# A graph-network kernel on one core: biases, source placing, weighing, drain order and empty slots rearranged

## The chip, the cores and the metric

The kernel runs on one NeuronCore of a Trainium2 chip. The metric is the device time of one execution, in microseconds (us). The engines are PE (TensorE, matrix products), DVE (VectorE), ACT (ScalarE), POOL (GpSimd) and SP (SyncE, which here only issues transfers). They run their own instruction streams and meet only at semaphores.

## The reference, cut to what matters

3125 nodes of 256 features, 50000 edges sorted by `dst`, eight edge types. Two graph layers stand in a residual frame:

```python
def _rgcn_conv(x, W, Wroot, b, src, dst, etype):      # run twice, ReLU between
    seg = dst * R + etype
    sums = segment_sum(x[src], seg); cnt = segment_sum(1, seg)
    mean = (sums / max(cnt, 1)).reshape(N, R, -1)
    return x @ Wroot + b + einsum('nrd,rde->ne', mean, W)

h = relu(layernorm(x));  x = x + rgcn2(relu(rgcn1(h)))
h = relu(layernorm(x))
# attention layer, 4 heads, grouped by src
xw = h @ W; e = exp(leaky_relu((xw @ Wl.T)[src] + (xw @ Wr.T)[dst]))
out = elu(segment_sum(e * xw[dst], src) / segment_sum(e, src) + b)
x = x + out
```

## The kernel before, in words

Nodes lie in 25 tiles of 128 rows; `xb` holds the residual and `acc` the running layer output, one row of a tile in each SBUF partition. Edges are sorted by tile of their target and cut into 416 chunks of 128 slots, which are handled in 104 groups of four. A chunk belongs to one tile. Some slots are empty: 416 x 128 is 53248, and there are 50000 edges. With these inputs the tiles fill 403 chunks by `dst` and 404 by `src`, so the last 13 and the last 12 chunks have no edge at all. An empty slot has row number 0 in `o.idx` and a lane number that matches nothing in `o.loc`, so its row is fetched and adds nothing.

**Stage 0** (to about 380 us): DVE normalises x (L804 to L815), finds which tile each edge goes to, ranks the tiles (L853), gives each edge its place by 25 scans and 25 predicated copies (`place_all`, L912), and then, with ACT and PE, turns the places into per-slot lists: 100 histogram blocks (L1013) and 60 permutation blocks (L942 to L949). The first 160 columns of the edge list go another way: POOL scatters them through DRAM with 160 indirect transfers (L362), which start when DVE has set `scatter_ready`, and loads the result back into `slot_i` (L366, `slots_in`). Beside this PE multiplies the 25 tiles by the eight relation weights and SP stores the products in `y_dram[0]`. `finish_order(by_dst, 0)` joins both ways, writes `dst_idx` and raises `idx_done`. Ahead of it DVE adds `bias1` to all of `acc` (L1041) and `bias2` to all of `xb` (L1046), 25 instructions each.

**Pass 1** (layer 1): POOL issues 416 indirect gathers (`gather`, L375), four per group; the ring `rows` has room for four groups, so the gathers of group g wait for the sums of group g - 4. PE sums the rows of each slot into its node by a product with a weighted one-hot matrix (L516), and DVE adds the sums to the tile in `acc` (L1060). The loop over slots s is written out by hand on each engine: `DUE[k]` is the group with which the tile of rank k is complete, and from slot `T1[k] = DUE[k] + 4` ACT copies that tile from `acc` into `feed` (L741), PE turns it (L396), ACT applies ReLU (L715), and PE makes the four pieces of its layer-2 product, one a slot (L407), and its root product (L401), which DVE adds to `xb` (L1119). SP stores the pieces in `y_dram[1]`. `order_by_src(s)` puts the ordering by `src` into the same slots: two tiles of `find_members` a slot from slot 3 on, then from slot `COUNT_AT` = 41 on one `scan` (L906) and one `take` (L910) a slot.

**Pass 2** (layer 2) gathers from `y_dram[1]` when all of it is stored. It sums into `xb`, normalises each finished tile, multiplies it by the attention weights and stores the table `attention_rows`; PE, ACT and DVE run the 104 permutation blocks of the order by `src` beside it. Near its end `finish_order(by_src, 1)` runs on DVE.

**Pass 3** (attention) gathers rows of that table into `arows` (tile name `cols`). For each group DVE makes the scores (L1172, L1177), ACT the exponentials (L776), DVE one product of 128 x 1024 that weighs the four chunks (`weigh`, L1184), PE the sums of 260 columns (L618), DVE four additions to `acc` (L1060), each of which waits for the one before. Finished tiles are normalised (L1198 to L1211) and stored.

## Time and profile before

| | |
|---|---|
| median of 3 runs | 2115.02 us (2113.36 to 2118.24) |
| the profiled execution, its own time | 2108.57 us |
| its span on the core | 2106.6 us |
| mean granted TensorE clock | 0.90 |
| busy share: PE, DVE, ACT, POOL | 80%, 73%, 42%, 68% |

The profiled execution lies 6.45 us under the median; 1.97 us lie outside its span. All positions in us below count from the span's start. An issue of POOL is busy time of POOL; what it moves lands later. A bracket at the end of a timeline row gives the idle time of that engine before the instruction and what ended it.

### The profile page before, as it was taken

What the parts mean: (1) busy time and instruction counts of PE and PEld (TensorE: products, weight loads), DVE (VectorE), ACT (ScalarE), POOL (GpSimd) and SP (SyncE); (2) the same over time, 40 slices, a digit from 0 to 9 for tenths busy, and PEclk for the clock granted to TensorE, in tenths of its full rate; (3) what the DMA queues carried; (4) which work ended last, traced back from release to release, by engine and by line L of the source; (5) the groups of instructions that cost most, each with busy time, mean ns of one, the idle gap of its engine ahead of it and who ended that gap; (6) DMA issues with size and microseconds to landing.
All of it is one profiled execution on the core that took longest, in us unless ns stands there. A gap on an engine that the chain in (4) does not pass through costs nothing.

```text
span 2106.6 us, 32265 instructions
## 1 busy us (share of the span) xinstructions
PE 1683.6 (80%) x7565; PEld 1089.5 (52%) x7565; DVE 1542.9 (73%) x4520; ACT 886.1 (42%) x2388; POOL 1438.6 (68%) x1416
## 2 busy tenths in 40 slices
PE   6999995688877788887777777777578878877885
PEld 3466553455544455554444444444356655656663
DVE  8999777765567764545888888888557777776775
ACT  2322664345434444544555555555322222232221
POOL 0177775677766667764777777777477777777773
PEclk9999998799989999999999999999777688677767
DMA  6333222255544555563333333333411111111113
GB/s 195 119 91 93 60 57 70 74 145 159 153 132 124 137 140 151 147 135 103 107 106 107 106 108 107 108 106 106 54 29 32 32 32 35 31 32 31 35 32 22
DMA packets 104146, 191.56 MB, mean 91 GB/s; under 512 B 33441, under 2 KB 45058, under 8 KB 103986
## 3 DMA queue, kind: packets, MB, share of 16 engines
q0 software_dynamic: 58432, 124.09, 26.3%
q1 hardware_dynamic: 45554, 65.61, 8.8%
q8 instruction: 66, 1.08, 0.2%
q14 instruction: 94, 0.77, 0.1%
HBM read 132.63 MB, written 56.79 MB: 90 GB/s over the span
## 4 chain that ended last, share of the span: by engine, by line
POOL 28%; PE 15%; issue 10%; DMA 8%; DVE 2%; ACT 1%; DVEq 0%; ACTq 0%; POOLq 0%; SPq 0%
POOL cols L375 19%; POOL rows L375 9%; PE bank L516 6%; DMA rows<-y_rows,dst_idx 6%; PE bank L407 3%; PE turn L443 1%; PE turn L441 1%; DMA cols<-attention_rows,src_idx 1%; PE turn L407 1%; DVE acc L1060 0%; ACT hot L725 0%; PE turn L401 0%; PE turn L506 0%; DVE cols L1184 0%; PE bank L396 0%
## 5 line engine op out<-in xcount | busy, mean ns | idle before, releaser
L375 POOL DMA_INDIRECT rows<-y_rows,dst_idx x832 | 802.6, 965 | 338.0 <-issue 223.1
L516 PE MATMUL bank<-rows,hot 128*128 128x256 f32 x1664 | 488.6, 411 | 177.4 <-DMA rows<-y_rows,dst_idx 122.0
L375 POOL DMA_INDIRECT cols<-attention_rows,src_idx x416 | 433.6, 1042 | 148.9 <-issue 124.6
L516 PEld LDWEIGHTS bank<-rows,hot 128*128 128x128 f32 x1664 | 287.8, 195 | 373.6 <-DMA rows<-y_rows,dst_idx 126.9
L1060 DVE TENSOR_TENSOR acc<-bank,acc 128x256 f32 (+1 forms) x832 | 354.1, 426 | 153.1 <-DVE acc L1060 65.1
L618 PE MATMUL bank<-cols,hot 128*128 128x260 f32 x832 | 320.9, 538 | 114.3 <-DVE acc L1060 114.2
L407 PE MATMUL bank<-w_sb,hT 128*128 128x512 f32 x700 | 338.3, 614 | 0.1
L362 POOL DMA_INDIRECT slots<-scatter_list x160 | 199.8, 1249 | 151.0 <-issue 151.0
L618 PEld LDWEIGHTS bank<-cols,hot 128*128 128x128 f32 x832 | 196.4, 261 | 199.1 <-DVE cols L1184 124.6
L441 PE MATMUL turn<-cols 125*128 125x416 f16 x656 | 226.8, 346 | 25.6 <-ACT cols L669 25.4
L669 ACT ACTIVATE cols<-cols,src_hi 125x128 f16<-125x128 f16 x416 | 154.6, 562 | 183.2 <-DVE cols L942 183.1
L443 PE MATMUL turn<-cols 125*128 125x416 f16 x656 | 226.5, 345 | 0.0
L1060 DVE TENSOR_TENSOR xb<-bank,xb 128x256 f32 x416 | 175.3, 421 | 66.9 <-DVE xb L1060 20.8
L407 PEld LDWEIGHTS bank<-w_sb,hT 128*128 128x128 f32 x700 | 125.6, 194 | 103.9 <-issue 102.3
L719 ACT ACTIVATE hots<-turn 128x512 f16<-128x512 f16 x104 | 62.1, 597 | 254.1 <-PE turn L506 254.1
L673 ACT ACTIVATE cols<-cols,src_lo 125x128 f16<-125x128 f16 x416 | 152.3, 559 | 0.0
L626 PEld LDWEIGHTS bank<-el_tab,hots 128*128 128x128 f32 x832 | 135.2, 236 | 28.3 <-issue 19.2
L776 ACT ACTIVATE cols<-zbuf 128x16 f32<-128x16 f32 x104 | 22.4, 216 | 294.1 <-DVE zbuf L1177 230.0
L725 ACT ACTIVATE hot<-hots,weight 128x128 f32<-128x128 f16 x416 | 134.7, 399 | 0.0
L626 PE MATMUL bank<-el_tab,hots 128*128 x832 | 127.2, 276 | 5.9 <-ACT hots L782 5.7
L1184 DVE TENSOR_TENSOR cols<-cols 128x1024 f32<-128x1024 f32 x104 | 127.3, 1224 | 0.6 <-ACT cols L776 0.6
L945 DVE TENSOR_SCALAR cols<-iota,src_chunk 125x416 f16<-125x416 f16 x416 | 117.6, 343 | 0.0
(189 smaller groups left out, 2016.4 us busy)
## 6 DMA issues: line engine op xcount, KB each, us to landing
y_rows<-ystage SPq DMA_DIRECT2D x200, 256.0 KB
rows<-y_rows,dst_idx POOLq DMA_INDIRECT x832, 2.8
cols<-attention_rows,src_idx POOLq DMA_INDIRECT x416, 2.5
w_sb<-in_L_gnn_W SPq DMA_DIRECT2D x4, 1024.0 KB, 10.1
out<-rows SPq DMA_DIRECT2D x24, 128.0 KB, 1.8
slots<-scatter_list POOLq DMA_INDIRECT x160
xb<-in_x SPq DMA_DIRECT2D x1, 2432.0 KB
attention_rows<-tabst SPq DMA_DIRECT2D x25, 34.0 KB, 2.2
```

The source lines that it names most:

```text
L362: pool.indirect_dma_start(out=slots_dram, out_offset=bass.IndirectOffsetOnAxis(ap=scatter_list[:, c, 0:1], axis=0), in_=scatter_list[:, c, ...
L375: pool.indirect_dma_start(out=ring[:, s, :], out_offset=None, in_=table, in_offset=bass.IndirectOffsetOnAxis(ap=o.idx[:, c:c + 1], axis=0) ...
L407: last = pe.matmul(ps[:, :], hT[:, place, k * P:(k + 1) * P], w_sb[:, k, n * 512:(n + 1) * 512], start=(k == 0), stop=(k == KH - 1))
L441: pe.matmul(perm_ps[0][:, 0:CHUNKS], lanes_hi[:, b, :, u], wide[:, 4 * b + u, :], start=False, stop=False, skip_group_check=True)
L443: last = pe.matmul(perm_ps[1][:, 0:CHUNKS], lanes_lo[:, b, :, u], wide[:, 4 * b + u, :], start=False, stop=False, skip_group_check=True)
L516: last = pe.matmul(sum_ps[p % 3][:, v * D:(v + 1) * D], hot[:, s, :], rows[:, s, :], start=True, stop=True)
L618: pe.matmul(bank[u][:, 0:AW], hot[:, r, :], arhs[:, r, :], start=True, stop=True).then_inc(summed3, 1)
L626: last = pe.matmul(bank[4 + g % 2][:, u * HEADS:(u + 1) * HEADS], hotT[:, g % 2, u * P:(u + 1) * P], el_tab[:, node_tile(ids[u], HEADS)], ...
L669: last = act.activation(lanes_hi[:, b, :, u], lanes[:, b, :, u], ACT.Copy, scale=o.hi[:, bass.ds(4 * g + u, 1)])
L673: last = act.activation(lanes_lo[:, b, :, u], lanes[:, b, :, u], ACT.Copy, scale=o.lo[:, bass.ds(4 * g + u, 1)])
L725: last = act.activation(hot[:, ring_slot(g, u), :], hot16[:, g % 4, :, u], ACT.Copy, scale=weight[:, 4 * g + u:4 * g + u + 1])
L1060: dve.tensor_tensor(to, source, to, ALU.add).then_inc(added, 1)
```

## The change

- `bias1` is no longer added to `acc` in stage 0. The copy of a finished tile into `feed` moves from ACT (L741) to DVE, which adds `bias1` on the way; it is done at the end of DVE's slot T1[k] - 1.
- `bias2` is added to `xb` by POOL: five instructions of five tiles (128 x 1280) each, after the normalisation and ahead of the scatter. DVE waits for them only ahead of pass 1.
- `find_members` by `src` takes one tile a slot instead of two; a scan and its take stand in two slots instead of one, from slot 42 to slot 91.
- `weigh` becomes four products of 128 x 256, one ahead of each of the four additions of the slot, and PE waits for each by itself.
- The last two tiles of pass 1 have T1 of 106 and 110 instead of 104 and 108.
- An empty slot in lane p gets row number p instead of 0; for that `is_equal` and one more instruction of 128 x 416 stand ahead of `idx_done` in `finish_order`.

```diff
-    T1 = [d + 4 for d in DUE]
+    T1 = [d + 4 for d in DUE[:-2]] + [DUE[-1] + 2, DUE[-1] + 6]
...
+            pool.wait_ge(b_in, 48)
+            pool.wait_ge(normed, TILES)
+            for n in range(5):
+                part = xb[:, n * 5 * D:(n + 1) * 5 * D].rearrange("p (t d) -> p t d", d=D)
+                last = pool.tensor_tensor(part, part, bias2[:, :].unsqueeze(1).broadcast_to([P, 5, D]), ALU.add)
+            last.then_inc(xb_biased, 1)
             pool.wait_ge(slots_zeroed, 16)
             pool.wait_ge(scatter_ready, 1)
...
-            gather(2, by_src, tab_dram, arows, rhs_done, 1)
+            gather(2, by_src, tab_dram, arows, rhs_done, 4)
...
-                    pe.wait_ge(rhs_done, g + 1)
                     pe.wait_ge(hot3_w, g + 1)
                     for u in range(4):
+                        pe.wait_ge(rhs_done, 4 * g + u + 1)
                         at_least(pe, added3, 4 * (g - 1) + u + 1)
...
-                k = tile_at(T1, s)
-                if k is not None:
-                    t = ranked_tile(ACTE, by_dst, k)
-                    act.wait_ge(added1, min(4 * DUE[k], CHUNKS))
-                    act.wait_ge(turned, TILES + k - 4)
-                    act.activation(feed[:, k % 5, :], acc[:, node_tile(t)], ACT.Copy).then_inc(fed, 1)
...
+                link(dve.tensor_scalar(empty[:, :], slot2_i[:, :], 0.0, None, ALU.is_equal))
+                link(dve.scalar_tensor_tensor(out=o.idx[:, :], in0=empty[:, :], scalar=lane_no[:, 0:1],
+                                              in1=o.idx[:, :], op0=ALU.mult, op1=ALU.add))
                 dve.nop().then_inc(idx_done, 1)
-                link(dve.tensor_scalar(empty[:, :], slot2_i[:, :], 0.0, None, ALU.is_equal))
...
-            def bias_tile(i, q):
-                t = 5 * i + q
-                dve.wait_ge(root_out, t + 1)
-                at_tile = acc[:, node_tile(t)]
-                dve.tensor_tensor(at_tile, at_tile, bias1[:, :], ALU.add)
-            turns(dve, bias_tile, TILES, 5)
-            with dve.Fori(0, TILES // 5) as i:
-                for q in range(5):
-                    at_tile = xb[:, node_tile(5 * i + q)]
-                    dve.tensor_tensor(at_tile, at_tile, bias2[:, :], ALU.add)
...
+            PLACE_AT = COUNT_AT + 1
...
-                elif COUNT_AT < s <= COUNT_AT + TILES:
-                    link(scan(by_src, s - COUNT_AT - 1))
-                    link(take(by_src, s - COUNT_AT - 1))
+                elif PLACE_AT <= s < PLACE_AT + 2 * TILES:
+                    k = (s - PLACE_AT) // 2
+                    link(scan(by_src, k) if (s - PLACE_AT) % 2 == 0 else take(by_src, k))
...
+                k = tile_at(T1, s + 1)
+                if k is not None:
+                    t = ranked_tile(DVE, by_dst, k)
+                    if k == 0:
+                        dve.wait_ge(wg2_done, 1)
+                    dve.wait_ge(added1, min(4 * DUE[k], CHUNKS))
+                    dve.wait_ge(turned, TILES + k - 4)
+                    dve.tensor_tensor(feed[:, k % 5, :], acc[:, node_tile(t)], bias1[:, :], ALU.add).then_inc(fed, 1)
...
-            def weigh(g):
-                a = 4 * (g % 4)
-                shape = [P, 4, HEADS, OD]
+            def weigh(g, u):
+                r = ring_slot(g, u)
+                shape = [P, HEADS, OD]
                 dve.wait_ge(e_done, g + 1)
...
-                g = s - 3
-                if 0 <= g < GROUPS:
-                    weigh(g)
                 g = s - 5
                 if 0 <= g < GROUPS:
                     ids = tile_ids(DVE, by_src, g)
-                    for u in range(4):
+                for u in range(4):
+                    if 0 <= s - 3 < GROUPS:
+                        weigh(s - 3, u)
+                    if 0 <= g < GROUPS:
                         dve.wait_ge(summed3, 4 * g + u + 1)
                         add_sum(4 * g + u, ids[u], bank[u][:, 0:AW], added3, acc, AW)
```

## Rows read from the trace of the kernel before

**Rows 1.** Busy time by engine in each pass: window, length, then us (instructions), clock, DMA share, GB/s.

```profile
379.80:941.40 561.60, 455.81 (x2146) 288.12 (x2146) 337.88 (x877) 251.56 (x651) 404.81 (x416) 0.94 0.53 139
972.20:1496.50 524.30, 404.66 (x1776) 242.23 (x1776) 445.59 (x1459) 294.05 (x922) 397.78 (x416) 0.98 0.39 105
1518.80:2078.90 560.10, 446.85 (x2048) 343.34 (x2048) 392.70 (x939) 155.97 (x351) 433.61 (x416) 0.75 0.17 32
```

**Rows 2.** Timeline of POOL, the first gather of each pass: start us, us, instruction [idle before].

```profile
379.80 1.07 POOL L375 DMA_INDIRECT rows<-y_rows,dst_idx  x1 [23.97 <-DVEq L963]
...
972.24 0.94 POOL L375 DMA_INDIRECT rows<-y_rows,dst_idx  x1 [30.85 <-DMA y_rows<-ystage]
...
1518.82 0.94 POOL L375 DMA_INDIRECT cols<-attention_rows,src_idx  x1 [22.38 <-DMA attention_rows<-tabst]
```

**Rows 3.** Waits of POOL in pass 1: total us, times, longest.

```profile
POOL rows L375 <- PE bank L516: 38.1, 26, 4.6
```

**Rows 4.** Timeline of DVE ahead of the first gather.

```profile
350.61 8.54 DVE L1041 TENSOR_TENSOR acc<-acc,bias 128x256 f32<-128x256 f32 x25
...
376.79 0.59 DVE L955 COPY weight<-turn 128x416 f32<-128x416 f32 x1 [2.78 <-PE turn L443]
```

**Rows 5.** Timeline of POOL: the scatter's first transfer, the slots' load, a long issue.

```profile
96.06 1.34 POOL L362 DMA_INDIRECT slots<-scatter_list  x1 [93.40 <-issue]
...
355.23 0.60 POOL L366 DMA_DIRECT2D slot_i<-slots  x1 [1.73 <-DMA slots<-scatter_list]
...
383.82 4.10 POOL L375 DMA_INDIRECT rows<-y_rows,dst_idx  x1 [0.30 <-issue]
```

**Rows 6.** Timeline of DVE at that long issue.

```profile
383.62 3.48 DVE L1053 TENSOR_TENSOR cols<-iota,et_f 128x3200 f16<-128x3200 f16 x1
```

**Rows 7.** Groups of instructions of POOL: busy us, mean ns.

```profile
L354 POOL IOTA iota<- 128x512 f16 x1 | 1.2, 1181 | 0.0
```

**Rows 8.** Waits of PE in stage 0 from 90 us on.

```profile
PE bank L461 <- DVEq L898: 3.1, 1, 3.1
```

**Rows 9.** Waits of PE in pass 1.

```profile
PE bank L396 <- ACT feed L741: 42.7, 21, 2.1
```

**Rows 10.** Timeline of PE in pass 1, the turns of two tiles that follow each other.

```profile
486.25 0.44 PE L396 MATMUL bank<-ident,feed 128*128 128x128 f32 x2 [2.09 <-ACT feed L741]
...
506.92 0.44 PE L396 MATMUL bank<-ident,feed 128*128 128x128 f32 x2 [2.08 <-ACT feed L741]
```

**Rows 11.** Timeline of DVE in pass 1, two scans that follow each other.

```profile
611.09 1.08 DVE L906 TENSOR_TENSOR_SCAN lists<-cols,start,zeros 125x416 f32<-125x416 uint8 x1
...
616.18 1.08 DVE L906 TENSOR_TENSOR_SCAN lists<-cols,start,zeros 125x416 f32<-125x416 uint8 x1
```

**Rows 12.** Timeline of PE after the last gather of pass 1.

```profile
951.41 1.89 PE L516 MATMUL bank<-rows,hot 128*128 128x256 f32 x8
...
957.99 0.44 PE L396 MATMUL bank<-ident,feed 128*128 128x128 f32 x2 [1.25 <-ACT feed L741]
```

**Rows 13.** The chain of waits, the last gather of pass 2 and of pass 3.

```profile
1495.50 9.24 DMA rows<-y_rows,dst_idx
...
2077.97 7.23 DMA cols<-attention_rows,src_idx
```

**Rows 14.** Transfers by issuing line: count, KB each, median us from issue to landing.

```profile
rows<-y_rows,dst_idx POOLq DMA_INDIRECT x832, 2.8
cols<-attention_rows,src_idx POOLq DMA_INDIRECT x416, 2.5
```

**Rows 15.** Busy time by engine at the end of pass 2, columns as in rows 1.

```profile
1484.00:1494.00 10.00, 8.07 (x32) 4.93 (x32) 6.35 (x21) 2.88 (x11) 7.57 (x8) 0.83 0.92 85
```

**Rows 16.** Timeline of DVE in pass 3, the product of a group and the additions after it.

```profile
2050.62 1.23 DVE L1184 TENSOR_TENSOR cols<-cols 128x1024 f32<-128x1024 f32 x1
...
2052.40 0.43 DVE L1060 TENSOR_TENSOR acc<-bank,acc 128x260 f32 x1 [0.21 <-DVE acc L1060]
```

**Rows 17.** Timeline of POOL at that product.

```profile
2051.38 1.28 POOL L375 DMA_INDIRECT cols<-attention_rows,src_idx  x1 [0.30 <-issue]
```

More of the change, by code:

```diff
@@ L78, in piece_at @@
         return None, None
-    COUNT_AT = next(T1[k] + 4 for k in range(3, TILES - 1) if T1[k + 1] - T1[k] == 5 and T1[k] >= 24)
+    COUNT_AT = next(T1[k] + 4 for k in range(3, TILES - 1) if T1[k + 1] - T1[k] == 5 and T1[k] >= TILES)
     y_dram = [nc.dram_tensor(f"y_rows{n}", (TILES * P * R, D), F32, kind="Internal").ap() for n in range(2)]
@@ L233, in build_gnn @@
         act_passed = sem("act_passed")
+        xb_biased = sem("xb_biased")
         landed = [sem(f"landed{s}") for s in range(16)]
@@ L1007, in _ @@
             order_tiles()
-            dve.wait_ge(b_in, 48)
             def hist_block(i, b):
@@ L1055, in _ @@
             relations(0, 16)
+            dve.wait_ge(root_out, TILES)
+            dve.wait_ge(b_in, 48)
+            dve.wait_ge(xb_biased, 1)
             def add_sum(c, tile, source, added, target, width):
@@ L1076, in order_by_src @@
                     find_tiles(src_i[:, :])
-                elif 3 <= s < 3 + TILES // 2 + 1:
-                    for k in range(2 * (s - 3), min(2 * (s - 3) + 2, TILES)):
-                        find_members(by_src, k)
-                elif s == 4 + TILES // 2:
-                    link(dve.drain())
-                    dve.nop().then_inc(counts_ready, 1)
-                elif s == 5 + TILES // 2:
+                elif 3 <= s < 3 + TILES:
+                    find_members(by_src, s - 3)
+                    if s == 2 + TILES:
+                        link(dve.drain())
+                        dve.nop().then_inc(counts_ready, 1)
+                elif s == 3 + TILES:
                     split_payload(1, by_src, src_i[:, :], lambda: dst_i[:, :])
```

12 lines of the change are left out of this document (6 added, 6 removed).

## The prediction

> **What bounds the kernel now.** I read the busy times by engine for each pass first [rows 1]. Each pass has 416 gathers issued by POOL. In pass 2 they take 524.30 us, 1.26 us each, and nothing but the next issue holds POOL: that is the pace of a pass when every other engine keeps up, though DVE is busier there than anywhere. Pass 1 takes 561.60 us and pass 3 560.10 us for as many gathers. So the reader should see POOL's queue as the clock of the kernel and ask of each edit what it does to it. Outside the passes POOL's clock stands still at three places [rows 2]: it waits 23.97 us for the indices, 30.85 us for the last stored piece between passes 1 and 2, and 22.38 us for the last table row between 2 and 3. In pass 1 it also waits 38.1 us in 26 pieces for PE, that is for a free ring slot [rows 3]; a plain gap between issues is 0.3 us, so 38.1 - 26 x 0.3 = 30.3 us are lost. In pass 3 it loses nothing by waiting, but its issues are longer: 433.61 us busy against 397.78 [rows 1]. After the last gather of pass 3 come 2106.6 - 2078.9 = 27.7 us of tail.
>
> **The biases.** DVE adds `bias1` in 25 instructions and 8.54 us [rows 4], and `bias2` right behind in as many of the same size; both stand ahead of the last permutation blocks and of `finish_order`, whose end the gather waits for. Both leave: from 350.61 to the next instruction about 2 x 8.4, -16.8 us. `finish_order` gets two instructions of 128 x 416 ahead of `idx_done`; that size takes 0.59 us in the copy of rows 4, so at most +1.2, and I take +1.0. Without the biases the copy at L955 starts at 360.0. The other input is the slot load, issued at 355.23 [rows 5]; with the 2.8 us of a gather's landing [rows 14] it is there at 358.0, ahead of its use at 361.2. The cover is only 3 us, but both sides shift together in what follows.
>
> The moved part is not free on POOL. No row shows POOL adding. Its nearest row is an iota that writes 512 elements in 1.18 us [rows 7], 2.31 ns each; five instructions of 1280 elements at that rate are 14.8 us, from the end of the normalisation on. POOL itself stands idle for 93.40 us until the scatter at 96.06 [rows 5], so its own queue absorbs them. The question is what they do to DVE, which ranks and places just then. The two share something [rows 5, 6]: DVE's instruction of 3.48 us with two inputs in SBUF began at 383.62, and POOL's issue begun at 383.82 lasted 4.10 us, where the mean of pass 2 is 397.78 / 416 = 0.96. If POOL's additions hold DVE in the same way, the delay D of DVE lies between 0 and 14.8 us. Scans, comparisons and ranks all have two SBUF inputs; only a few one-input instructions of the 0.59 us class can run beside, some 2 us. I take D = 12, nearer the upper end. D passes on in full: PE already waits 3.1 us for DVE's tile ranking [rows 8], and the scatter of 160 transfers starts when DVE has the places, so the slot load shifts by D as well. First gather: -16.8 + 1.0 + 12 = **-3.8 us**, between -15.8 and +0.2.
>
> The Trainium skill ("SBUF — State Buffer", section "Who interferes with whom") says that a DVE instruction with two SBUF inputs and a GpSimd instruction that reads SBUF exclude each other, whichever starts first. The trace agrees for one of the two orders, by the 4.10 us [rows 5, 6]. Its "GPSIMD Engine Reference" (section 3.1) gives 4497 ns for an addition of 2048 fp32 elements; worked out from that, an estimate, five of 1280 are 14.1 us, D would be about 12 too, and the rule speaks against this part of the change.
>
> **Pass 1.** Twenty-one times PE stood 42.7 us in all for ACT's copy into `feed` [rows 9], because ACT makes it behind that slot's other work. From the turn of one tile to the next, four slots, PE takes 506.92 - 486.25 = 20.67 us [rows 10], POOL 4 x 4 x 1.26 = 20.2 us: PE is the slower by a little. DVE now makes the copy at the end of the slot before, ahead of additions that PE awaits anyway, so the 2.1 us vanish: 18.6 us. DVE gains 25 instructions of about 0.42 us, one per tile. In the 25 slots with a scan and a take DVE needs 616.18 - 611.09 = 5.09 us a slot [rows 11], above POOL's 5.04. A slot without its take, an instruction of 416 columns like the copy of 0.59 us in rows 4, takes 4.5, one without its scan of 1.08 takes 4.0. The slots with `find_members` get lighter as well. All three are under POOL's pace. Of the 30.3 us I count **-27**; the rest I leave to single collisions. Ends: -30 and -15, the latter if DVE's turn slots, where it waits for the root product and then has both additions and a scan ahead of it, still overrun.
>
> **Between passes 1 and 2.** POOL's last issue ends at 972.24 - 30.85 = 941.39, its data land 2.8 us after its start, at about 943.2, but PE makes the last sums at 951.41 [rows 12]: it lags by its backlog. With PE on pace the last sum starts at landing. What follows is then: last sums 0.7, turn and ReLU 0.9, three pieces at 1.72 (between the two lines of rows 12 lie the sums' 1.89, two pieces and the wait of 1.25: (6.58 - 1.89 - 1.25) / 2), read-out 0.7, and from the turn at 957.99 to the next gather 14.25 as now. Sum 21.7, from 943.2: 23.5 us after the last issue instead of 30.85, **-7**. The new T1 of the last two tiles puts two more pieces behind the last sum, some 3.5 us which this sum contains, and takes them from between the sums. Ends -9 and -2.
>
> **Between passes 2 and 3.** The last gather of pass 2 lands 9.24 us after its issue begins [rows 13], the median one 2.8 [rows 14]. The last 13 chunks are all empty, and each fetches row 0 into 128 partitions. The transfer engines are 92% busy there while they move 85 GB/s, against 39% at 105 GB/s in the pass [rows 15, 1]. Different rows should restore the median: -6.4. The chain behind it is unchanged but for the added instruction, +0.6: **-5.8 us**, between -6.5 and 0.
>
> **Pass 3.** POOL's extra 35.8 us [rows 1] are 0.34 us a group. One case shows how [rows 16, 17]: the product at L1184 runs from 2050.62 for 1.23 us, and the issue that began inside it took 1.28 us, 0.32 more than the mean of pass 2. With 4 issues in 5.39 us, 0.91 of them begin in a product, at 0.38 us each, where the mean rest of the product is 0.61. Four products of 256 columns take about 0.43 us each, as an addition does. Then 4 x 4 x 0.43 / 5.1 = 1.35 issues a group begin in one, with a mean rest of 0.21. At the same share 0.62 each costs 0.13, 18 us in the pass, and 17 are gained; if the first 0.24 us of a rest cost nothing, which is the other reading of 0.38 against 0.61, 6 us stay and 30 are gained. I take **-25**; ends -35 and -8. DVE's own time: each addition waits 0.21 us for the one before [rows 16], and a product now fills that gap, so four pairs take about 4 x 0.78 = 3.1 us against 1.2 + 4 x 0.64 = 3.8. PE's additional waits are met product by product. ACT loses 25 copies of pass 1; it bounds nothing.
>
> **Tail.** The last gather lands after 7.23 us instead of the median 2.5 [rows 13, 14]: -4.7; the last slot with products and additions gives 0.6 more: **-5.5**, between -6.5 and -1.
>
> **Sum.** -3.8 - 27 - 7 - 5.8 - 25 - 5.5 = -74.1 us. On the profiled execution's 2108.57 this gives 2034.5; the median lies 6.45 above it, so 2115.0 - 74 = **2041 us** as a median.
>
> **Rivals.** (a) POOL's additions do not hold DVE, D = 0: 12 us less, 2029. For it: no row shows POOL holding DVE. Against: the 4.10 us [rows 5, 6]. (b) Short products hold POOL as much as the long one did, at 1.35 x 0.21 a group, and chance collisions more: pass 3 gains only 8, 2058. For it: twice as many starts of such instructions. (c) Pass 1 stays off POOL's pace since DVE, not ACT, was the deeper cause: of 27 us only 13 come, and the drain starts late, -2 instead of -7: 2060. For it: in a turn slot DVE still has the root product to add (L1119) ahead of the additions that PE awaits. (d) The other side: DVE becomes the bound of pass 3. If each of the eight instructions of a slot costs 0.64 us like a waiting addition [rows 16], instead of 0.35 to 0.43, they take 5.1 us. DVE's other work is 392.70 / 104 - 1.23 - 4 x 0.43 = 0.83 us a group [rows 1], about 1.3 with its gaps: 6.4 us against 5.39, +105 us less the other 49, 2171. It decides once a product with its addition takes over (5.04 - 1.3) / 4 = 0.93 us, and slower than before begins at (5.39 + 49 / 104 - 1.3) / 4 = 1.14. Against: the products depend on nothing but an exponential that is long done. (e) That spreading the empty rows changes no landing: 11 us more, 2052; the 92% speak against [rows 15].
>
> **Chances.** Forecast 0.60, (a) 0.12, (b) 0.10, (c) 0.10, (d) 0.03, (e) 0.05. The good ends of the terms together would be -103, 2012; the bad ones without (d) -26, 2089; neither comes whole. Two in ten outside leave 2016 to 2065, which holds (a), (b), (c) and (e). A measurement of this kernel tells about 0.2% (4 us) from no change. Faster by more: 0.96; within: 0.01; slower: 0.03.
>
> **What would show it.** Right: the first gather near 376; the places (scatter start) later than 96.06 by about D; PE's wait for `feed` gone; the waits of POOL for PE in pass 1 under 10 us; 23 and 17 us ahead of passes 2 and 3; POOL's mean issue in pass 3 under 1.0 us; last gathers landing in under 3.5 us. Wrong: a first gather near 364, POOL waiting for DVE's products, or a mean issue in pass 3 that stays above 1.02 us.

## The result, and the profile after

| | before | changed |
|---|---|---|
| median | 2116.61 us (4 runs, 2113.36 to 2118.24) | 2028.95 us (4 runs, 2027.96 to 2030.45) |
| profiled execution, its own time | 2108.57 us | 2029.35 us |
| its span | 2106.6 us | 2027.5 us |

The ratio is 0.9588, with a 95% interval from 0.9572 to 0.9605: faster. The two spans differ by 79.1 us, the medians by 87.7. The difference between these two numbers is no part of the change: the profiled execution of the kernel before lay 8 us under its own median, that of the changed kernel 0.4 us above.

**Stage by stage.** I lay the span of each kernel out along POOL's queue, as the prediction did. The three windows of the passes for the changed kernel (columns as in rows 1):

```profile
379.59:915.69 536.10, 468.55 (x2176) 290.57 (x2176) 350.28 (x910) 247.99 (x638) 409.56 (x416) 0.97 0.54 148
939.32:1463.42 524.10, 405.26 (x1792) 242.87 (x1792) 447.46 (x1461) 294.57 (x923) 397.59 (x416) 0.99 0.37 106
1479.80:2005.30 525.50, 441.18 (x2052) 326.27 (x2053) 389.98 (x1253) 155.16 (x353) 398.97 (x416) 0.78 0.15 34
```

| stage (us) | before | changed | difference | predicted |
|---|---|---|---|---|
| up to the first gather | 379.8 | 379.6 | -0.2 | -3.8 |
| pass 1 | 561.6 | 536.1 | -25.5 | -27 |
| between passes 1 and 2 | 30.8 | 23.6 | -7.2 | -7 |
| pass 2 | 524.3 | 524.1 | -0.2 | 0 |
| between passes 2 and 3 | 22.3 | 16.4 | -5.9 | -5.8 |
| pass 3 | 560.1 | 525.5 | -34.6 | -25 |
| tail | 27.7 | 22.2 | -5.5 | -5.5 |
| sum | 2106.6 | 2027.5 | -79.1 | -74.1 |

In pass 3 the busy time of POOL was 433.61 us [rows 1] and is now 398.97, for the same 416 issues, as little as in pass 2. The waits of POOL for PE in pass 1 show what is left of the 38.1 us of [rows 3]: between 360 and 905 us (total us, times, longest) there are four, and none is longer than a plain gap between issues:

```profile
POOL rows L384 <- PE bank L525: 1.2, 4, 0.3
```

The groups of POOL over the whole span give busy us and mean ns of one issue for passes 1 and 2 together and for pass 3, then the idle time before them and what ended it:

```profile
L384 POOL DMA_INDIRECT rows<-y_rows,dst_idx x832 | 807.1, 970 | 287.3 <-issue 226.5 <-PE bank L525 26.5 <-DMA y_rows<-ystage 23.7
L384 POOL DMA_INDIRECT cols<-attention_rows,src_idx x416 | 399.0, 959 | 142.9 <-issue 119.5 <-DMA attention_rows<-tabst 16.4 <-DVE cols L1191 7.0
```

**Stage 0 is where the reader should look longest**, for there nothing was gained, though 50 additions left DVE. Timeline of POOL in the changed kernel, the additions of `bias2`, the scatter's first transfer, the load and the first gathers:

```profile
48.51 14.28 POOL L366 TENSOR_TENSOR xb<-xb,bias 128x1280 f32<-128x1280 f32 x5 [45.85 <-DVE acc L818]
109.85 1.34 POOL L371 DMA_INDIRECT slots<-scatter_list  x1 [47.07 <-issue]
...
368.39 0.61 POOL L375 DMA_DIRECT2D slot_i<-slots  x1 [1.73 <-DMA slots<-scatter_list]
379.59 1.08 POOL L384 DMA_INDIRECT rows<-y_rows,dst_idx  x1 [10.60 <-DVEq L970]
```

Timeline of DVE in the same kernel, beside those additions:

```profile
48.27 0.20 DVE L859 TENSOR_SCALAR tot_i<-bank 128x51 int32<-128x51 f32 x1
48.51 0.19 DVE L860 TENSOR_SCALAR start<-bank 128x25 f32<-128x25 f32 x1
48.85 2.59 DVE L862 TENSOR_SCALAR tot_i<-tot_i 128x51 int32<-128x51 int32 x1 [0.15 <-DVE start L860]
51.48 2.82 DVE L863 CAST nch<-tot_i 128x51 f32<-128x51 int32 x1
54.33 2.81 DVE L866 SCALAR_TENSOR_TENSOR key<-nch,iota 128x25 f32<-128x25 f32 x1
57.17 2.78 DVE L868 SCALAR_TENSOR_TENSOR key<-nch,lane_no 128x1 f32<-128x1 f32 x1
59.99 3.47 DVE L874 TENSOR_TENSOR lists<-key 125x625 f32<-125x625 f32 x1
```

One of POOL's five instructions takes 14.28 / 5 = 2.86 us, and five of DVE's, one of them with a single element per lane, last 2.59 to 3.47 us: DVE gets one instruction in for each of POOL's. The scatter starts at 109.85 instead of 96.06 [rows 5], 13.8 us later, and the load at 368.39 instead of 355.23.

**The two ends of pass 1.** PE no longer waits for `feed` anywhere in pass 1 (21 waits, 42.7 us, in [rows 9]). Its last sums now come with the landing of the last gather, and the gap follows from them. Timelines of the changed kernel, PE and then POOL, to set against [rows 12] and [rows 2]:

```profile
917.50 0.70 PE L525 MATMUL bank<-rows,hot 128*128 128x256 f32 x2 [0.23 <-DMA rows<-y_rows,dst_idx]
918.04 0.38 PE L405 MATMUL bank<-ident,feed 128*128 128x128 f32 x2
...
925.09 0.41 PE L405 MATMUL bank<-ident,feed 128*128 128x128 f32 x2 [0.78 <-ACT ystage L749]
```

```profile
914.71 0.95 POOL L384 DMA_INDIRECT rows<-y_rows,dst_idx  x1 [0.30 <-issue]
939.32 0.94 POOL L384 DMA_INDIRECT rows<-y_rows,dst_idx  x1 [23.65 <-DMA y_rows<-ystage]
```

The last sum starts 2.8 us after the last issue began (914.71). Before, the last group's sums at 951.41 [rows 12] began 10.0 us after the last issue had ended (941.39).

**The ends of passes 2 and 3.** The last gather of each now lands as any other does (chain of waits of the changed kernel, to set against [rows 13]), and the transfer engines are 39% busy in the last stretch of pass 2 (columns as in rows 1) where they were 92% busy [rows 15]:

```profile
1462.47 2.56 DMA rows<-y_rows,dst_idx
...
2004.28 2.55 DMA cols<-attention_rows,src_idx
```

```profile
1451.00:1461.00 10.00, 8.14 (x39) 5.01 (x38) 8.24 (x26) 4.40 (x16) 7.58 (x8) 1.00 0.39 109
```

**Pass 3 in detail.** Timeline of DVE in the changed kernel, one slot, which answers to [rows 16], and POOL's beside it:

```profile
1701.34 0.42 DVE L1191 TENSOR_TENSOR cols<-cols 128x256 f32<-128x256 f32 x1
1701.68 0.42 DVE L1058 TENSOR_TENSOR acc<-bank,acc 128x260 f32 x1
1702.02 0.42 DVE L1191 TENSOR_TENSOR cols<-cols 128x256 f32<-128x256 f32 x1
1702.35 0.42 DVE L1058 TENSOR_TENSOR acc<-bank,acc 128x260 f32 x1
...
1703.36 0.41 DVE L1191 TENSOR_TENSOR cols<-cols 128x256 f32<-128x256 f32 x1
```

```profile
1702.21 1.03 POOL L384 DMA_INDIRECT cols<-attention_rows,src_idx  x1 [0.30 <-issue]
1703.56 1.04 POOL L384 DMA_INDIRECT cols<-attention_rows,src_idx  x1 [0.30 <-issue]
```

Products and additions follow each other every 0.34 us, with no gap. The issue of 1702.21 began in a product that had 0.23 us to run, and took 0.09 us more than an undisturbed one (0.94); that of 1703.56 had 0.21 us ahead of it and took 0.10 more.

### The profile page after: what moved, and what is told of

Its sections match the earlier page's. It is cut to its first block, busy times and chain, and to the rows that moved or that the text cites. A ratio compares the mean times of both kernels' runs of the same rounds, so it can differ in the third digit from the quotient of the medians.

```text
span 2027.5 us, 32786 instructions
## 1 busy us (share of the span) xinstructions
PE 1680.3 (83%) x7565; PEld 1067.3 (53%) x7565; DVE 1546.7 (76%) x4809; ACT 876.7 (43%) x2363; POOL 1422.8 (70%) x1421
## 4 chain that ended last, share of the span: by engine, by line
POOL 34%; PE 26%; issue 14%; DVE 10%; DMA 9%; DVEq 1%; ACT 1%; POOLq 0%; ACTq 0%; SPq 0%
POOL rows L384 20%; POOL cols L384 14%; PE bank L416 8%; PE bank L525 6%; DMA rows<-y_rows,dst_idx 6%; PE turn L450 3%; PE turn L452 3%; DMA cols<-attention_rows,src_idx 3%; DVE acc L1058 2%; PE bank L442 2%; DVE xb L1058 1%; DVE cols L948 1%; PE turn L416 1%; DVE cols L1191 1%; PE bank L410 1%
## 5 line engine op out<-in xcount | busy, mean ns | idle before, releaser
L384 POOL DMA_INDIRECT cols<-attention_rows,src_idx x416 | 399.0, 959 | 142.9 <-issue 119.5
L525 PEld LDWEIGHTS bank<-rows,hot 128*128 128x128 f32 x1664 | 281.0, 192 | 385.0 <-DMA rows<-y_rows,dst_idx 131.1
L416 PE MATMUL bank<-w_sb,hT 128*128 128x512 f32 x700 | 333.9, 607 | 0.6 <-ACT hT L724 0.5
L627 PEld LDWEIGHTS bank<-cols,hot 128*128 128x128 f32 x832 | 186.1, 250 | 175.4 <-issue 119.5
L450 PE MATMUL turn<-cols 125*128 125x416 f16 x656 | 223.9, 341 | 8.7 <-ACT cols L678 8.6
L452 PE MATMUL turn<-cols 125*128 125x416 f16 x656 | 223.3, 340 | 0.0
L1191 DVE TENSOR_TENSOR cols<-cols 128x256 f32<-128x256 f32 x416 | 173.1, 417 | 0.9 <-ACT cols L779 0.6
L635 PEld LDWEIGHTS bank<-el_tab,hots 128*128 128x128 f32 x832 | 128.5, 225 | 31.0 <-issue 22.4
L779 ACT ACTIVATE cols<-zbuf 128x16 f32<-128x16 f32 x104 | 22.4, 216 | 282.0 <-DVE zbuf L1184 277.3
L635 PE MATMUL bank<-el_tab,hots 128*128 x832 | 120.7, 268 | 6.0 <-ACT hots L785 5.7
```

The costliest lines, as they stand in the source:

```text
L384: pool.indirect_dma_start(out=ring[:, s, :], out_offset=None, in_=table, in_offset=bass.IndirectOffsetOnAxis(ap=o.idx[:, c:c + 1], axis=0) ...
L416: last = pe.matmul(ps[:, :], hT[:, place, k * P:(k + 1) * P], w_sb[:, k, n * 512:(n + 1) * 512], start=(k == 0), stop=(k == KH - 1))
L450: pe.matmul(perm_ps[0][:, 0:CHUNKS], lanes_hi[:, b, :, u], wide[:, 4 * b + u, :], start=False, stop=False, skip_group_check=True)
L452: last = pe.matmul(perm_ps[1][:, 0:CHUNKS], lanes_lo[:, b, :, u], wide[:, 4 * b + u, :], start=False, stop=False, skip_group_check=True)
L525: last = pe.matmul(sum_ps[p % 3][:, v * D:(v + 1) * D], hot[:, s, :], rows[:, s, :], start=True, stop=True)
L627: pe.matmul(bank[u][:, 0:AW], hot[:, r, :], arhs[:, r, :], start=True, stop=True).then_inc(summed3, 1)
```

## The experiments

Twelve runs follow, of eleven kernels (e11 is e1 again). Where a single execution is given, its span is compared with the span of 2027.5 us. Four executions of the changed kernel lie within 2.5 us and all those of the kernel before, over the three sets that were timed, within 19 us (2104.69 to 2123.89), so from a single execution I read stages, not the whole.

All the stage numbers stand here once, each worked out from POOL's timeline of that kernel as above (first gather: position; others: length; mean issue of POOL in us in brackets; a scatter within 1 us of the changed kernel's is not told apart):

| kernel | span | scatter at | first gather | pass 1 | gap 1-2 | gap 2-3 | pass 3 | tail |
|---|---|---|---|---|---|---|---|---|
| changed | 2027.5 | 109.8 | 379.6 | 536.1 (0.985) | 23.6 | 16.4 | 525.5 (0.959) | 22.2 |
| e1_rows_alone | 2111.2 | 96.2 | 382.0 | 565.5 (0.972) | 30.9 | 16.6 | 568.4 (1.062) | 22.9 |
| e11_rows_again | 2103.4 | 96.2 | 381.9 | 565.4 (0.972) | 30.9 | 16.6 | 560.9 (1.044) | 22.8 |
| e2_weigh_one | 2062.0 | as changed | 379.1 | 536.3 | 23.5 | 16.5 | 560.3 (1.043) | 22.4 |
| e5_weigh_two | 2048.7 | as changed | 380.2 | 534.9 | 23.5 | 16.7 | 547.0 (1.011) | 22.9 |
| e4_weigh_row | 2038.7 | as changed | 378.5 | 535.9 | 23.6 | 16.6 | 537.0 (0.987) | 23.3 |
| e3_no_bias2 | 2011.6 | 96.1 | 365.4 | 534.4 | 23.6 | 16.6 | 525.1 | 21.8 |
| e6_scan_together | 2025.8 | as changed | 379.9 | 533.4 (0.975) | 23.4 | 16.6 | 525.5 | 22.2 |
| e7_feed_act | 2059.1 | as changed | 380.2 | 556.8 (0.996) | 32.5 | 16.5 | 525.9 | 21.8 |
| e8_drain_old | 2025.5 | as changed | 379.8 | 534.3 | 21.2 | 16.4 | 526.1 | 22.0 |
| e9_bias2_pe | 2019.9 | 96.2 | 364.5 | 534.5 (0.981) | 30.9 | 17.0 | 526.3 | 21.8 |
| e10_best | 2021.6 | 96.2 | 366.1 | 538.8 (0.977) | 28.1 | 16.7 | 525.8 | 22.0 |
| e12_bias2_slots | 2015.3 | 96.2 | 365.4 | 536.5 (0.986) | 23.7 | 16.5 | 527.0 (0.963) | 22.2 |

Pass 2 lay between 523.5 and 525.7 us in every one of them.

### The empty rows alone

```diff
 (kernel before, finish_order)
-                dve.nop().then_inc(idx_done, 1)
                 link(dve.tensor_scalar(empty[:, :], slot2_i[:, :], 0.0, None, ALU.is_equal))
+                link(dve.scalar_tensor_tensor(out=o.idx[:, :], in0=empty[:, :], scalar=lane_no[:, 0:1],
+                                              in1=o.idx[:, :], op0=ALU.mult, op1=ALU.add))
+                dve.nop().then_inc(idx_done, 1)
```

> The kernel before with one part of the change alone: empty slots get different row numbers (and the two instructions ahead of the indices). Theory (all-empty chunks land late because 128 partitions fetch one row): the wait ahead of pass 3 falls from 22.4 to about 16.5 us and the tail from 27.7 to about 23, the last gathers of passes 2 and 3 land in under 3 us instead of 9.2 and 7.2; pass 1 and its drain stay (561.6 and 30.9 us), since PE is late there anyway; in all -11 us against the kernel before, about 2098. Rival (the late landings come from transfers that pile up, whatever the row): all waits stay and the time is that of the kernel before, +1.

Measured: 2113.10 us against 2107.03 of the kernel before on the same chip. The two stages that the edit is about did what they should: 16.6 us instead of 22.3 between passes 2 and 3, and a tail of 22.9 instead of 27.7. The first gather came 2.2 us later. But pass 3, which the edit leaves alone, was 8 us longer than before. So the kernel ran again, nine times:

> The kernel before with the empty rows spread, once more, now timed. In its one look it took 2113 us, 6 more than the kernel before on that chip, though the wait ahead of pass 3 and the tail fell as expected (by 5.8 and 4.8 us): pass 3 was 8.3 us longer by more starts of POOL inside the long product, pass 1 by 3.9. If those are chance, the ratio over rounds is below 1, 0.993 to 0.998; if the spread rows themselves shift POOL's starts into the products, it is 1.00 or above.

Measured: 2107.10 us median (9 runs, 2103.58 to 2112.42) against 2112.64; ratio 0.9975 (0.9961 to 0.9989). The short stages repeat to 0.1 us, pass 3 is back at 560.9. The 8 us of the first execution lie in the length of POOL's issues (mean 1.062 against 1.044 us, 7.4 us in 416): a chance pattern of collisions. The edit alone gives about 5 us: -5.7 between the passes and -4.9 in the tail, against +2.1 ahead of the first gather and some 4 us in pass 1, whose cause I don't know.

### The weighing: one product, two, four in a row

```diff
 e2 (changed kernel, slot loop of pass 3): one product of 128 x 1024 as before
-                for u in range(4):
-                    if 0 <= s - 3 < GROUPS:
-                        weigh(s - 3, u)
+                if 0 <= s - 3 < GROUPS:
+                    weigh(s - 3)
 e5: two products of 128 x 512, ahead of additions 0 and 2
-                    if 0 <= s - 3 < GROUPS:
+                    if u % 2 == 0 and 0 <= s - 3 < GROUPS:
 e4: four products of 128 x 256, all ahead of the four additions
+                for u in range(4):
+                    if 0 <= s - 3 < GROUPS:
+                        weigh(s - 3, u)
```

> The changed kernel with the weighing as one product of 128 x 1024 a group again. Theory (a long DVE instruction with two SBUF inputs holds POOL's issue until it ends): POOL's mean issue in pass 3 goes from 0.96 to about 1.04 us, pass 3 from 525.5 to about 560 us, the time from 2029 to about 2064; first gather, pass 1 and the drains as in the changed kernel. Rival (pass 3 was shortened by the empty rows, since DVE no longer falls behind at late landings): pass 3 stays under 532 us.

> The changed kernel with the four products of a group in a row, ahead of its four additions, instead of one ahead of each. If the size of the product is what counts for POOL: mean issue at 0.96 to 0.98 us, pass 3 at 526 to 534 us. If placing them between the additions counts (DVE finishes a group sooner): pass 3 at 545 or more and POOL waiting for DVE. I expect the first, +2 us at most.

> The changed kernel with two products of 128 x 512 a group. A dose between four (0.43 us each) and one (1.23 us). If a start of POOL inside a product waits for its rest less a free 0.15 us, a product of about 0.70 us costs 4 x 2 x 0.70 / 5.2 = 1.08 starts a group at 0.22 us, 24 us in the pass against 4 in the changed kernel and 39 in the kernel before: pass 3 at about 545. If only products longer than the gap between issues count: pass 3 at 530 or less.

Measured for pass 3: 560.3 us with one product, 547.0 with two, 537.0 with four in a row, 525.5 with four between the additions. The first number is that of the kernel before (560.1), so the whole gain of pass 3 comes from this edit, and from nothing else of the change. The 537.0 us of e4 lie in neither of the ranges expected of it, 526 to 534 or 545 and more: length and placing both count. How a long product holds an issue shows in e2's timelines, DVE and then POOL:

```profile
1703.10 1.23 DVE L1191 TENSOR_TENSOR cols<-cols 128x1024 f32<-128x1024 f32 x1
...
1707.60 1.23 DVE L1191 TENSOR_TENSOR cols<-cols 128x1024 f32<-128x1024 f32 x1
```

```profile
1703.86 1.28 POOL L384 DMA_INDIRECT cols<-attention_rows,src_idx  x1 [0.30 <-issue]
1705.44 0.94 POOL L384 DMA_INDIRECT cols<-attention_rows,src_idx  x1 [0.31 <-issue]
...
1707.94 1.70 POOL L384 DMA_INDIRECT cols<-attention_rows,src_idx  x1 [0.30 <-issue]
```

The first product ends at 1704.33 and the issue that began inside it at 1705.14; the second ends at 1708.83 and its issue at 1709.64. Both issues end 0.81 us after the product, and an undisturbed one takes 0.94: the price of a start inside a product is the rest of the product less 0.13 us. I then went through all issues of pass 3 and took, for each, the DVE instruction in which it began and what it took beyond 0.947 us:

| kernel | starts in a product | slowed | us lost |
|---|---|---|---|
| before, 1 x 1024 | 84 | 79 | 38.6 |
| e2, 1 x 1024 | 83 | 79 | 39.5 |
| e5, 2 x 512 | 100 | 88 | 24.6 |
| e4, 4 x 256 in a row | 107 | 97 | 14.6 |
| changed, 4 x 256 between additions | 74 | 38 | 4.5 |

Where two instructions of DVE overlap by some hundredths of a microsecond, the later one counts; slowed is an issue of 0.98 us or more. The issues of the pass lost 39.7 us in all before and lose 5.1 in the changed kernel, the rest of it to other instructions with two inputs in SBUF. The difference is 34.6 us, the whole gain of the pass; the gaps between the issues are the same 126.5 us in both.

What follows: the loss falls with the length of one product, since only its rest counts and 0.13 us of that is free. But length alone does not give the 4.5: e4 has the same products and loses 14.6. Between additions an issue often begins in an addition (134 starts in the changed kernel, 92 in e4; none was slowed in the changed kernel, and one of an addition's inputs is in PSUM). And 36 of the 74 starts in a product were not slowed at all: 31 came close to its end, with at most 0.16 us left, and five within 0.03 us of its start, which is free as well. In the kernel before, too, four of the five starts that were not slowed came within 0.04 us of the start of a product that had over 1.2 us to run. The theory of length alone is refuted by e4; that of length and placing together fits all five rows.

The Trainium skill ("SBUF — State Buffer", section "Who interferes with whom") says that `tensor_tensor`, unlike `tensor_copy`, was not seen to stall a DMA that GpSimd issues. These runs differ: with both inputs in SBUF it lengthens the issue from 0.94 up to 1.70 us here, and 79 of 84 starts in one pass were slowed. The measurement decides.

### `bias2` left out

```diff
 (changed kernel; the second layer's bias is left out)
-            for n in range(5):
-                part = xb[:, n * 5 * D:(n + 1) * 5 * D].rearrange("p (t d) -> p t d", d=D)
-                last = pool.tensor_tensor(part, part, bias2[:, :].unsqueeze(1).broadcast_to([P, 5, D]), ALU.add)
-            last.then_inc(xb_biased, 1)
...
-            dve.wait_ge(xb_biased, 1)
```

> The changed kernel without POOL's five additions; the second bias of layer 2 is left out. Theory (they lock DVE out for their whole 14.3 us): DVE's first ranking instructions take 0.2 us each instead of 2.6 to 3.5, the scatter starts at about 96 instead of 109 us, the first gather at about 366 instead of 379.6, the time falls by about 13 us to 2016. Rival (the first gather is bound by the scatter or PE anyway and POOL's additions are covered): the first gather stays above 375.

Measured: span 2011.6 us, first gather at 365.4, 14.2 us earlier, and everything behind it unchanged. The timeline of DVE, at the place of the held instructions, shows the cause:

```profile
47.99 0.19 DVE L856 TENSOR_SCALAR tot_i<-tot_i 128x51 int32<-128x51 int32 x1 [0.15 <-DVE start L854]
48.21 0.19 DVE L857 CAST nch<-tot_i 128x51 f32<-128x51 int32 x1
48.43 0.19 DVE L860 SCALAR_TENSOR_TENSOR key<-nch,iota 128x25 f32<-128x25 f32 x1
48.66 0.16 DVE L862 SCALAR_TENSOR_TENSOR key<-nch,lane_no 128x1 f32<-128x1 f32 x1
48.85 0.81 DVE L868 TENSOR_TENSOR lists<-key 125x625 f32<-125x625 f32 x1
```

The five instructions that took 14.47 us beside POOL's additions take 1.54 without them: 12.9 us, and each waited for the one of POOL that was running. They are the ranking of the tiles, and everything up to the scatter hangs on it.

### Scan and take in one slot; the old `T1` of the last tiles

```diff
 e6 (changed kernel, order_by_src)
-                elif PLACE_AT <= s < PLACE_AT + 2 * TILES:
-                    k = (s - PLACE_AT) // 2
-                    link(scan(by_src, k) if (s - PLACE_AT) % 2 == 0 else take(by_src, k))
+                elif PLACE_AT <= s < PLACE_AT + TILES:
+                    link(scan(by_src, s - PLACE_AT))
+                    link(take(by_src, s - PLACE_AT))
 e8 (changed kernel)
-    T1 = [d + 4 for d in DUE[:-2]] + [DUE[-1] + 2, DUE[-1] + 6]
+    T1 = [d + 4 for d in DUE]
```

> The changed kernel with each scan and its take in one slot again (25 slots from 42 on). Theory (two causes in pass 1, ACT's copy into feed and the 25 heavy slots; each alone put PE's tile above POOL's 20 us): pass 1 from 536.1 to 540 to 550 us, with POOL's waits for PE in 600 to 750 us only. Rival (the copy into feed was the whole of it): pass 1 stays within 2 us of 536.

> The changed kernel with the last two tiles of pass 1 in their old slots (T1 of 104 and 108). My reckoning of the drain had two more pieces behind the last sums in the new order, some 3.5 us. If PE is on pace, the old order then has a shorter drain: the wait ahead of pass 2 at about 20 instead of 23.7 us. Rival: the pieces among the last sums hold up the sums and additions and the wait is 24 us or more.

Measured: pass 1 took 533.4 us with scan and take together and 536.1 with them apart. The spreading gained nothing. With them together POOL lost 1.3 us waiting for PE, and less by long issues (mean 0.975 against 0.985 us, 3.8 us in 416). PE does fall behind where a slot has both: in the middle of the pass its sums begin up to 18.6 us after the issue of their gather, against 14.9 in the changed kernel. The ring of four groups holds that, and at the end of the pass the lag is 2.6 us. With the old `T1` the gap is 21.2 us instead of 23.6: the new drain order costs 2.4 us where PE is on pace. The spans, 2025.8 and 2025.5, lie about 2 us under that of the changed kernel, which is no more than its own spread.

### The copy into `feed` back on ACT

```diff
 (changed kernel; the copy without the first layer's bias, which is left out)
-                    dve.tensor_tensor(feed[:, k % 5, :], acc[:, node_tile(t)], bias1[:, :], ALU.add).then_inc(fed, 1)
+                    act.activation(feed[:, k % 5, :], acc[:, node_tile(t)], ACT.Copy).then_inc(fed, 1)
```

> The changed kernel with the copy into feed on ACT again, in the slot of the turn; it leaves out the bias of layer 1. Theory: PE waits 2.1 us at each turn again, 20.7 us a tile of four slots against POOL's 20.0, so POOL waits about 0.7 us for each such tile once the ring's lead is used up: pass 1 at 545 to 552 us. Rival (the heavy slots were the whole of it): pass 1 stays within 2 us of 536.

Measured: pass 1 took 556.8 us (+20.7), more than the 545 to 552 expected, and the gap 32.5 us (+8.9), 29.6 together. In the waits of this kernel in pass 1 (total us, times, longest) PE has again what [rows 9] showed, and POOL a part of what [rows 3] did:

```profile
PE bank L405 <- ACT feed L750: 43.1, 21, 2.1
POOL rows L384 <- PE bank L525: 22.7, 22, 4.7
```

So of the 32.7 us that the change gained in pass 1 and behind it, 29.6 come back with ACT's copy. Scan and take stand apart in this kernel, and the kernel before had them together: the waits beyond the plain gap are 16.0 us here against 30.3, but the issues take 0.996 us against 0.973, 9.5 us in 416, and the pass is only 4.8 us shorter. While PE is late, spreading them moves most of the loss from one place to the other. The two kernels also differ in `find_members`, in the empty rows and ahead of pass 1, so this comparison is rougher than the others.

### Other places for `bias2`

```diff
 e9 (e3, but PE adds bias2 with the root product: one more product of one row by ones)
+                if bias is not None:
+                    last = pe.matmul(ps[:, 0:D], ones[0:1, :], bias[0:1, :], start=False, stop=True)
 e10 (e9 with the old T1, scan and take together, and the relation masks in five pieces)
-                if s == 1:
-                    relations(16, CHUNKS)
+                if s % 4 == 1 and 16 + 20 * s - 20 < CHUNKS:
+                    relations(16 + 20 * (s - 1), min(16 + 20 * (s + 3), CHUNKS))
```

> The changed kernel without POOL's additions, and the second bias added by PE instead: one more product of a row of ones with the bias row, 128 x 256, in each root product of pass 1 (about 0.45 us a tile, in slots where PE has 1.4 us a tile to spare, and twice in the drain). Theory: as without the additions, the first gather at about 366 us, pass 1 unchanged, the drain 0.9 us longer: 2015 us, ratio to the kernel before 0.953. If PE has no room, pass 1 is longer by up to 25 x 0.45 = 11 us: 2026.

> The kernel that the runs so far point to: the second bias by PE, the last two tiles of pass 1 in their old slots (the drain 2.5 us shorter in the run of that part), scan and take in one slot again (2.7 us shorter), and the relation masks in five pieces of 80 chunks in slots 1 to 17 instead of one instruction of 3.5 us, which held one issue of POOL for 2.5 us. Expected from the stages: 2029 - 13 - 2.5 - 2.5 - 2 = 2009 us, ratio 0.950. If the three small parts are noise of the collisions, it is 2013 to 2016, no better than the one with PE's bias alone.

Measured for e9: 2019.36 us median (4 runs, 2016.88 to 2021.71), ratio 0.9550 (0.9533 to 0.9566). The first gather came at 364.5, as hoped. But the gap between passes 1 and 2 went back to 30.9 us. PE's timeline near the end of the pass shows why:

```profile
900.54 1.03 PE L404 MATMUL turn<-wroot_sb,hT 128*128 128x256 f32 x4
901.49 0.69 PE L407 MATMUL turn<-bias,ones 1*128 1x256 f32 x2
...
904.26 2.35 PE L521 MATMUL bank<-rows,hot 128*128 128x256 f32 x8 [1.01 <-DVE acc L1054]
907.18 1.13 PE L521 MATMUL bank<-rows,hot 128*128 128x256 f32 x4 [0.57 <-DVE acc L1054]
```

The product of a single row takes 0.69 us, two thirds of the root product's 1.03, and PE, which had just kept up, makes its last sums of the pass behind schedule again. The very last begins 9.7 us after the issue of its gather, against 2.8 in the changed kernel: 6.9 of the 7.3 us by which the gap grew. POOL's rows have the gap:

```profile
898.00 0.95 POOL L378 DMA_INDIRECT rows<-y_rows,dst_idx  x1 [0.30 <-issue]
929.87 0.94 POOL L378 DMA_INDIRECT rows<-y_rows,dst_idx  x1 [30.92 <-DMA y_rows<-ystage]
```

e10, built as the best of all, was not better: 2024.15 us where 2009 was expected (5 runs, 2020.24 to 2028.75), ratio 0.9580 (0.9562 to 0.9598). The old `T1` again gave 2.8 us in the gap (28.1), but pass 1 was 4.3 us longer, with 5.9 us of waiting beyond the plain gap where e9 had none. The masks in pieces did what they should: in the first 50 us of the pass long issues cost 0.5 us, against 3.0 in e9. The six waits all lie between 632 and 724 us, in and just behind the stretch in which each slot has a scan and its take (580 to 717 us). That points at the scans and takes beside PE's additional work; no run has the two without the rest.

The last run took the work from PE:

```diff
 e12 (e3, but DVE adds bias2, one tile in each of its slots 0 to 24 of pass 1)
+                if s < TILES:
+                    link(dve.tensor_tensor(xb[:, node_tile(s)], xb[:, node_tile(s)], bias2[:, :], ALU.add))
```

> The changed kernel without POOL's five additions; DVE adds bias2 to one tile of 128 x 256 in each of its slots 0 to 24 of pass 1, ahead of the ordering by source. Theory (the first gather pays for DVE being held beside POOL's additions, and a pass is paced by POOL as long as PE and DVE keep under its pace): first gather at 365 as without bias2 at all, pass 1 at 534 to 536 us, since 25 instructions of 0.43 us can lengthen at most some eight issues by 0.1 to 0.2 us, and 23.6 us ahead of pass 2, because PE gets no work, unlike the version in which PE adds bias2 and where this gap was 30.9 us: span 2012 to 2013, ratio 0.952. Rival (any work added to the slots of pass 1 comes back as lag at its end, whichever engine does it, since PE waits for DVE's additions 78 times in the pass): gap of 27 to 31 us, span 2016 to 2020, no better than the version with bias2 on PE.

Measured: 2016.80 us median (6 runs, 2015.73 to 2019.29), ratio 0.9552 (0.9525 to 0.9579), span 2015.3. First gather at 365.4, pass 1 536.5, gap 23.7:

```profile
900.93 0.95 POOL L378 DMA_INDIRECT rows<-y_rows,dst_idx  x1 [0.31 <-issue]
925.53 0.95 POOL L378 DMA_INDIRECT rows<-y_rows,dst_idx  x1 [23.65 <-DMA y_rows<-ystage]
```

The theory holds: the gap is set by PE's lag, and 25 additions on DVE in these slots make none. The comparison with e9 changes two things, though: the engine, and the place, since these additions are over by slot 24 while PE's product comes with every tile up to the end. Which of the two counts, no run separates. The span is 2 to 3 us above the expected 2012 to 2013, since pass 1 lies at the upper end of what was expected and pass 3 happened to take 1.5 us more. By the medians both e9 and e12 are 10 to 12 us under the changed kernel; the interval of e9 lies clear of the changed kernel's (0.9572 to 0.9605), that of e12 just touches it, because the runs of the kernel before beside it spread from 2104.69 to 2123.89 us.

## Why the prediction came out as it did

The median was predicted as 2041 us (2016 to 2065) and is 2028.95. Of the 12 us between, 5.1 are terms of the sum (2034.5 predicted for the profiled execution, 2029.35 measured). That they are so few is in part luck: pass 3 gave 9.6 us more than its term, the first gather 3.6 and pass 1 1.5 less than theirs. The other 6.9 are the step "the median lies 6.45 above it": I carried the distance of one execution from its median over to the changed kernel, whose four executions lie within 2.5 us, the profiled one 0.4 above their median. Why the kernel before spreads so much more is open; that its long products and its waits for ACT make it so is a guess.

**First gather (-3.8 predicted, -0.2 measured).** The mechanism was right: POOL's additions hold DVE, and e3 shows it. The mis-sized term is D, taken as 12. POOL's 14.28 us lie close to the estimate of 14.8 from the iota. From the Trainium skill ("GPSIMD Engine Reference", section 3.1) the estimate was 14.1 us; the trace agrees with that too. But I gave D a discount of 2 us for one-input instructions that could run beside them, and there were hardly any: the integer shift at L862 and the cast at L863 were held like the rest, so the scatter came 13.8 us later: 12.9 by the five held instructions and 0.9 because DVE began that piece later than in the kernel before, which differs from one execution to the next (the scatter starts at 109.0 to 109.9 us in the kernels that keep the additions). Up to the restart of the permutation blocks the changed kernel had lost 15.4 us of the 16.8 that the biases gave (that point is at 366.01, and was at 350.61, where the biases began); the last 1.6 us of this I can't name. In e1 and e11, which have neither POOL's additions nor the moved biases, the first gather also comes 2.1 us later, where the two additional instructions explain 1.1. These cost 1.1 us here too, as assumed.

The exchange of `bias2` between DVE and POOL was a loss. Timeline of DVE in the kernel before, its 25 additions:

```profile
359.06 8.47 DVE L1046 TENSOR_TENSOR xb<-xb,bias 128x256 f32 x25
```

They took 8.47 us of the way to the first gather, and POOL's five cost it 14.2 (e3): some 5.7 us more, an estimate, since no run leaves `bias2` on DVE in stage 0. That stage 0 still came out even is due to `bias1`, whose 8.4 us left it. e3, e9 and e12, without POOL's additions, all have the first gather near 365.

**Pass 1 (-27, -25.5).** The size was right, and the cause, ACT's copy, was the one named: e7 gives back 20.7 us in the pass and 8.9 behind it. The waits beyond the plain gap, 30.3 us, went away whole, and 4.7 us came back as longer issues (409.56 us busy against 404.81 [rows 1]) where 3.3 had been left to collisions. Too much was made of the step "In the 25 slots with a scan and a take DVE needs 5.09 us a slot, above POOL's 5.04". The reading itself stands: between the two scans of [rows 11] DVE sat idle only twice:

```profile
614.07 0.99 DVE L1060 TENSOR_TENSOR acc<-bank,acc 128x256 f32 x2 [0.33 <-issue]
615.27 0.99 DVE L1060 TENSOR_TENSOR acc<-bank,acc 128x256 f32 x2 [0.21 <-PE bank L516]
```

But 0.05 us above POOL's pace in each of 25 slots is 1.3 us, not a second cause beside ACT's copy. With PE on pace and scan and take together e6 loses just 1.3 us by waits, and its pass is 2.7 us shorter than that of the changed kernel: splitting them was worth nothing.

**Between passes 1 and 2 (-7, -7.2).** Right, by the step named: the last sum now starts at landing, 2.8 us after the last issue. e9 is the counter-proof, since one more product of 0.69 us on PE per tile brings the old gap back. That the new `T1` costs was expected, 3.5 us; e8 has 2.4.

**Between passes 2 and 3, and the tail (-5.8, -5.9; -5.5, -5.5).** Right, and e1 and e11 have both without the rest of the change. The last gathers land 2.56 us after their issue instead of 9.24 and 7.23 [rows 13].

**Pass 3 (-25, -34.6).** The mechanism was right, and e2 gives all of it back. The mis-sized term is the remaining price of the short products: 18 us were taken, 4.5 measured. I chose "at the same share 0.62" over "if the first 0.24 us of a rest cost nothing", and the second reading was the nearer one (0.13 us are free). The number of starts was off as well: 1.35 a group, 140 in the pass, were assumed as if the issues fell at random, and 74 fell in a product. POOL's 1.25 us an issue and DVE's 0.67 us a pair are both regular, and a slowed issue shifts the next ones, so the starts need not be random; that this is the reason is argued, not shown.

**Rivals.** (a), no holding of DVE, had 2029 us, the very number that was measured, and that is chance: it is refuted by the held instructions, by e3, and by a first gather at 379.6 where it needed one near 364. (b), short products that hold POOL as long, is refuted by the 4.5 us; e5 and e4 lie in order between. (c), DVE as the deeper cause in pass 1, is refuted by the changed kernel itself: POOL no longer waits in pass 1, and the gap behind it fell by 7.2 us. (d), DVE as the bound of pass 3: DVE's instructions follow each other at 0.34 us where the rival needed 0.64, and POOL's gaps in the pass add up to 126.5 us, as before. (e), no effect of the spread rows, is refuted by e1 and e11.

## What to carry to other kernels

When POOL's queue is the clock, look at each DVE instruction with two inputs in SBUF that runs beside it: its length sets what a collision costs, so cut it into pieces and put work that reads PSUM between them. Before you move work from a busy engine to an idle one, ask what the two engines share; here POOL's additions in SBUF held DVE for as long as they ran, 14.3 us, and took back more than the 8.5 us that they saved. An engine that just keeps pace may have no room for even 0.7 us a tile: put such work where nobody waits, and check the stage's end, not only its body, for the lag.

## What the runs showed of the hardware that was not expected

- While POOL ran its additions of 2.86 us each, DVE instructions with one input in SBUF were held as well as those with two: an int32 shift of 51 columns took 2.59 us and a cast 2.82, where both take 0.19 without POOL's additions.
- An indirect issue that begins within a DVE product ends 0.81 us after the product's end; 0.13 us of overlap cost nothing. An issue that begins within 0.03 us of the product's own start is not lengthened either (five starts in the changed kernel). Additions that take one input from PSUM did not lengthen an issue that began in them (134 starts).
- A product of one row on PE (1 x 256 in fp32, two instructions) takes 0.69 us where the root product of 256 rows takes 1.03.
